# Batch norm moved into the last attention head, and the output projection mixed per tile in the feed-forward block

## The edit

The edges' ticks move from 34..228 to 26..200. The block between the attention and the feed-forward block is gone. The gather of the node sums, their division, the mean, the squares and the scale of the batch norm are now issued in the ticks of the last head; the mean is taken about the mean of the first tile. For the first four tiles the first three pairs of heads of the output projection are computed at the end of the attention block; the rest of the projection stands in the feed-forward block, tile by tile, with the residual add, the statistics, the normalisation and the transposes. Two of the ten tiles are turned to columns between the convolution's matmuls. The number of expert weight buffers goes from five to four, and the first shares its memory with the projection's weights.

```diff
-        FIRST_TICK, LAST_TICK = 34, 228
+        FIRST_TICK, LAST_TICK = 26, 200
         TICK_OF = [FIRST_TICK + g * (LAST_TICK - FIRST_TICK) // (NG - 1) for g in range(NG)]
-        TICKS = max(MH * NU + 14, LAST_TICK + 13)
+        LAST_PUT = LAST_TICK + 11
+        AT_DIVIDE, AT_CENTRE, AT_MEAN, AT_SQUARE, AT_VAR = (LAST_PUT + i for i in (6, 8, 9, 9, 11))
+        MIXED = 4
+        AT_PARTIAL, AT_MIX = MH * NU + 1, MH * NU + 2
+        AT_MOMENTS = AT_VAR + NT + 1
+        AT_DEVIATION, AT_SCALED = AT_MOMENTS + 1, AT_MOMENTS + 3
+        TICKS = MH * NU + 14
...
 # SyncE
+                        if tick == FIRST_TICK:
+                            sp.wait_ge(s_v, NT)
+                            sp.wait_ge(s_q, len(QK))
+                            sp.wait_ge(s_ctc, 2)
+                            sp.dma_start(w_o, a["wo_t"].rearrange("(k p) o -> p k o", p=P)).then_inc(s_wo, 16)
+                        if tick == LAST_PUT + 1:
+                            sp.wait_ge(s_wide, NG)
+                            sp.wait_ge(s_acc, NC)
+                            sp.wait_ge(s_pv, (MH - 2) * NU)
+                            sp.wait_ge(s_xpad, 1)
+                            sp.dma_start(x1[0:LAST, NT - 1, :], a["x"][(NT - 1) * P:N, :]).then_inc(s_xin, 16)
...
 # GpSimd, behind the gathers of the edges
+                    pool.wait_ge(s_sum, NG)
+                    for b in range(2):
+                        pool.wait_ge(s_put[b], 16 * GH * len(range(b, NG, 2)))
+                    pool.wait_ge(s_acc, NC)
+                    pool.memset(x1[:, NT - 1, :], 0.0).then_inc(s_xpad, 1)
+                    for t in range(NT):
+                        pool.indirect_dma_start(got[t].rearrange("p h j -> p (h j)"), None, acc_table,
+                                                bass.IndirectOffsetOnAxis(ap=last_i[:, t:t + 1], axis=0)).then_inc(s_node[t], 16)
...
 # VectorE, in the order of one tick
+                        if 0 <= tick - AT_DIVIDE < NT:
+                            divide(tick - AT_DIVIDE)
+                        if 0 <= tick - AT_CENTRE < NT:
+                            centre(tick - AT_CENTRE)
+                        if 0 <= tick - AT_MIX < MIXED:
+                            add_mixed(tick - AT_MIX)
+                        if tick == AT_MOMENTS:
+                            moments()
+                        if tick == AT_SCALED:
+                            scales()
                         for pair in range(MH // 2):
                             end = (2 * pair + 2) * NU
                             if tick == end + 5:
                                 invert(pair)
                             if end + 11 <= tick < end + 14:
                                 normalise(pair, tick - end - 11)
+                        for t in range(NT):
+                            if tick == AT_SCALED + t:
+                                add_node(t)
...
+                    def add_node(t):
+                        step(dve.tensor_tensor(node[t], node[t], by_node_head(scale_bn), ALU.mult))
+                        if t == 0:
+                            dve.wait_ge(s_xin, 16 * 4)
+                        step(dve.tensor_tensor(by_node_head(x1[:, t, :]), by_node_head(x1[:, t, :]), node[t], ALU.add))
+                        if t >= MIXED:
+                            step(dve.tensor_tensor(x1[:, t, :], x1[:, t, :], mean, ALU.add))
...
 # ScalarE
+                        if 0 <= tick - AT_SQUARE < NT:
+                            squares(tick - AT_SQUARE)
+                        if tick == AT_DEVIATION:
+                            act.wait_ge(s_mom, 1)
+                            act.activation(scale_bn, spare, ACT.Sqrt).then_inc(s_dev, 1)
...
 # TensorE
+                        if tick == AT_DIVIDE + 1:
+                            sum_first()
+                        if 0 <= tick - AT_MEAN < NT:
+                            sum_nodes(tick - AT_MEAN)
+                        if 0 <= tick - AT_VAR < NT:
+                            sum_squares(tick - AT_VAR)
+                        if 0 <= tick - AT_PARTIAL < MIXED:
+                            mix_three(tick - AT_PARTIAL)
...
 # feed-forward block
-            XW, XB = 5, 4
-            w_x = [sb(f"w_x{b}", [P, 2 * EW + HT]) for b in range(XW)]
+            XW, XB = 4, 4
+            w_x = [w_keep] + [sb(f"w_x{b}", [P, 2 * EW + HT]) for b in range(1, XW)]
...
+                    def mix(t):
+                        if t >= 3:
+                            pe.wait_ge(s_x, t - 2)
+                        bank = up[3 + t % 3][:]
+                        for k in range(KT - 1 if t < MIXED else 0, KT):
+                            ins = pe.matmul(bank, att_out[:, k, t * P:(t + 1) * P], w_o[:, k, :], start=(k == (KT - 1 if t < MIXED else 0)),
+                                            stop=(k == KT - 1))
+                        ins.then_inc(s_m, 1)
...
-                    for t in range(NT):
-                        dve.tensor_scalar(yn[:, t, :], x1[:, t, :], mv[:, t, 0:1], rstd[:, t:t + 1],
-                                          ALU.subtract, ALU.mult).then_inc(s_yn, 1)
-                        if t >= 1:
-                            to_columns(t - 1)
-                    to_columns(NT - 1)
-                    for n in range(GATES_AT + 2):
+                    for t in range(NT + 3):
+                        if t < NT:
+                            dve.wait_ge(s_m, t + 1)
+                            dve.tensor_tensor(x1[:, t, :], x1[:, t, :], up[3 + t % 3][:], ALU.add).then_inc(s_x, 1)
+                            dve.wait_ge(s_x, t + 1)
+                            dve.bn_stats(stats[:, t, :], x1[:, t, :]).then_inc(s_xs, 1)
+                            dve.wait_ge(s_xs, t + 1)
+                            dve.bn_aggr(mv[:, t, :], stats[:, t, :]).then_inc(s_xv, 1)
+                        if 0 <= t - 1 < NT:
+                            u = t - 1
+                            dve.wait_ge(s_xd, u + 1)
+                            dve.reciprocal(rstd[:, u:u + 1], std[:, u:u + 1]).then_inc(s_xr, 1)
+                            dve.wait_ge(s_xr, u + 1)
+                            dve.tensor_scalar(yn[:, u, :], x1[:, u, :], mv[:, u, 0:1], rstd[:, u:u + 1],
+                                              ALU.subtract, ALU.mult).then_inc(s_yn, 1)
+                        if t == 4 or t == 7:
+                            split_conv(t // 7)
+                        if 0 <= t - 3 < NT:
+                            to_columns(t - 3)
```

More of the change, by code:

```diff
@@ L93, in layer @@
         ones = keep("ones", [P, P])
+        ones_r = keep("ones_r", [1, P], F32R)
         x1 = keep("x1", [P, NT, D])
         eps_ln = keep("eps_ln", [P, 1])
-        mv_x1 = keep("mv_x1", [P, NT, 2])
+        att_rc = keep("att_rc", [P, KT, HALO])
+        att_out = att_rc[:, :, 0:NP]
+        w_keep = keep("w_keep", [P, 2 * KT * HID + HT])
+        w_o = w_keep[:, 0:KT * D].rearrange("p (k o) -> p k o", k=KT)
         gat = ExitStack()
@@ L482, in layer @@
             v_now = [sb(f"v_now{b}", [P, NT, 2 * MD]) for b in range(NS)]
-            k_f, q_f = ([sb(f"{name}_f{b}", [P, 512]) for b in range(2)] for name in ("k", "q"))
+            kq_f = sb("kq_f", [P, 4, 512])
+            k_f, q_f = ([kq_f[:, 2 * i + b, :] for b in range(2)] for i in range(2))
             k_two = sb("k_two", [P, N])
             q_two = sb("q_two", [P, NP])
-            v_f = [f[:] for f in k_f]
+            v_f = k_f
             prob = sb("prob", [P, 3, 512])
@@ L507, in layer @@
             mine_t = in_x1(4).rearrange("p (c e) -> p c e", c=NB)
+            got = [feats[t // NB][:, t % NB, 0:GH * (GC + 1)].rearrange("p (h j) -> p h j", h=GH) for t in range(NT)]
+            node = [g[:, :, 0:GC] for g in got]
+            square = [feats[3][:, b, 0:D] for b in range(2)]
+            centre_of, mean, scale_bn, spare = (feats[f][:, 2 + b, 0:D] for f in (2, 3) for b in range(2))
             ksum, b_v = in_x1(5), in_x1(6)
-            inverse = x1_flat[:, 7 * NB * P:7 * NB * P + NP]
+            inverse = kq_f[:].rearrange("p i n -> p (i n)")[:, 0:NP]
+            rec_flat_all, v_flat = (t[:].rearrange("p a b -> p (a b)") for t in (rec_all, v_now[2]))
+            bias, shift_b = (rec_flat_all[:, i * D:(i + 1) * D] for i in range(2))
+            gamma, shift_a = (v_flat[:, i * D:(i + 1) * D] for i in range(2))
+            shift_row = [k_one[2][0:1, i * D:(i + 1) * D] for i in range(2)]
+            node_weight = sb("node_weight", [P, 2, GH])
             other = sb("other", [P, NB, WD])
@@ L594, in layer @@
             s_e = sem("dve_edge_steps")
+            s_wo = sem("wo_loaded")
+            s_bnc = sem("batch_norm_constants_loaded")
+            s_xpad = sem("x_padded_again")
+            s_xin = sem("x_loaded_again")
+            s_node = [sem(f"sums_of_tile_{t}_gathered") for t in range(NT)]
+            s_div = sem("node_tile_divided")
+            s_first = sem("first_tile_summed")
+            s_cen = sem("node_tile_centred")
```

(137 more changed lines are left out.)

180 lines of the change are left out of this document (35 added, 145 removed).

## The program it belongs to

```python
xn = layernorm(x)
# graph attention: messages summed by target node, then batch norm over all nodes
out = segment_sum(h[src] * ex, dst) / (denom + 1e-16) + bias
gnn = (out - out.mean(0)) / sqrt(out.var(0) + 1e-5) * gamma + beta
# full attention: eight heads of 64
att = softmax(relu(q) @ relu(k).T / (k_sum + 1e-6)) @ v
mix = att @ Wo.T + bo
x = x + gnn + mix
# feed-forward: the layer-normed rows go through convolutions, a router and ten experts
y = layernorm(x)
x = x + layernorm(y + experts(y, gates(router_conv(y))) + shared_conv(y)) * ln_g + ln_b
```

## Baseline

| | |
|---|---|
| time, median of 3 runs | 1479.44 us (1474.54 to 1503.26) |
| time of the profiled execution | 1472.25 us |
| its span | 1470.4 us |
| TensorE matmul busy | 1204.8 us (82% of the span) |
| VectorE busy | 833.7 us (57%) |
| GpSimd busy | 513.6 us (35%) |
| ScalarE busy | 338.2 us (23%) |
| granted TensorE clock, mean | 0.902 |
| busy from 600 to 750 us: TensorE, VectorE | 143.01 us, 120.04 us of 150 |
| busy from 899 to 1028 us: TensorE, VectorE | 65.75 us, 90.76 us of 129 |

### One profiled run, no edit

How to read it: one execution, slowest core, us unless ns; L and a number is a source line. 1 busy time by engine, 2 the same in 40 slices (tenths; PEclk the granted TensorE clock), 3 DMA queues, 4 the chain that set the end, 5 groups by cost and what they waited for, 6 DMA issues and landing times. The chain is left out here.

```text
span 1470.4 us, 18354 instructions
## 1 busy us (share of the span) xinstructions
PE 1204.8 (82%) x6416; PEld 764.9 (52%) x6416; DVE 833.7 (57%) x1922; ACT 338.2 (23%) x708; POOL 513.6 (35%) x522
## 2 busy tenths in 40 slices
PE   1928898898999999999999991933999899999910
PEld 1513343354565656565565660412887788666600
DVE  7994365343778778887878761868001310333345
ACT  0101220233233332424233330022111100233310
POOL 2006777775343433444333422444000027111100
PEclk9968999898899999999999995975999999999965
DMA  9401331425646546665555765203211335588633
GB/s 359 163 23 42 85 88 60 94 45 145 152 129 173 158 130 158 177 171 138 148 134 151 133 114 172 58 0 77 62 43 28 38 121 192 162 289 306 243 106 110
DMA packets 128835, 190.30 MB, mean 129 GB/s; under 512 B 41917, under 2 KB 85613, under 8 KB 124729
## 3 DMA queue, kind: packets, MB, share of 16 engines
q1 hardware_dynamic: 100824, 119.28, 27.6%
q0 software_dynamic: 27344, 68.82, 18.1%
q10 hardware_dynamic: 576, 1.05, 0.2%
HBM read 148.11 MB, written 48.55 MB: 134 GB/s over the span
## 5 line engine op out<-in xcount | busy, mean ns | idle before, releaser
L1043 PE MATMUL summed<-prob,v_now 128*128 128x512 f32 (+1 forms) x480 | 235.8, 575 | 0.2
L704 POOL DMA_INDIRECT rec_table<-rec,row_i x167 | 168.8, 1011 | 159.6 <-issue 159.6
L1030 PE MATMUL logits_mn<-q_twice,k_both 128*128 128x512 f32 (+1 forms) x240 | 170.5, 711 | 0.4 <-ACT prob L918 0.4
L918 ACT ACTIVATE prob<-logits_mn 128x512 f32<-128x512 f32 (+1 forms) x240 | 125.2, 526 | 191.4 <-PE logits_mn L1031 189.3
L717 POOL DMA_INDIRECT feat_c<-feature_table,row_i x104 | 106.1, 1020 | 151.7 <-PE acc_ps L1077 127.3
L717 POOL DMA_INDIRECT xn_t<-feature_table,row_i x104 | 104.4, 1004 | 152.0 <-PE acc_ps L1077 127.4
L761 DVE TENSOR_REDUCE part_max<-logits_nm 128x1 f32<-128x512 f32 x150 | 102.8, 685 | 71.5 <-PE logits_nm L1006 71.5
L1557 PE MATMUL up<-yn_t_hi,w_hi 128*128 128x512 f32 (+1 forms) x360 | 129.7, 360 | 2.9 <-DVE w_lo L1756 2.9
L1557 PE MATMUL up<-yn_t_lo,w_hi 128*128 128x512 f32 (+1 forms) x360 | 129.0, 358 | 0.0
L1557 PE MATMUL up<-yn_t_hi,w_lo 128*128 128x512 f32 (+1 forms) x360 | 128.8, 358 | 0.0
L1006 PE MATMUL logits_nm<-k_both,q_twice 64*128 64x512 f32 (+1 forms) x226 | 96.5, 454 | 31.5 <-DVE part_max L761 23.7
(11 more groups left out here) (315 smaller groups left out, 2047.9 us busy)
## 6 DMA issues: line engine op xcount, KB each, us to landing
w_x<-in_experts SPq DMA_DIRECT2D x29, 1025.0 KB, 7.8
acc_table<-rec SPq DMA_DIRECT2D x208, 64.5 KB, 3.0
tok<-token_table SPq DMA_DIRECT2D x29, 256.0 KB, 7.9
q_two<-q_table SPq DMA_DIRECT2D x16, 320.0 KB
token_table<-in_x SPq DMA_DIRECT2D x2, 2500.0 KB, 17.9
k_two<-k_table SPq DMA_DIRECT2D x16, 312.5 KB
x<-in_x SPq DMA_DIRECT2D x6, 768.0 KB, 6.4
w_f<-in_sh_w SPq DMA_DIRECT2D x6, 768.0 KB, 5.1
```

Source lines behind the costliest of these rows:

```text
L704: pool.indirect_dma_start(rec_table, bass.IndirectOffsetOnAxis(ap=row_i[:, c:c + 1], axis=0), rec[:, c, :], None, bounds_check=P * NC - 1, ...
L918: act.activation(prob[0:rows(m), k % 3, 0:n], logits_mn[k % 2][0:rows(m), 0:n], ACT.Exp).then_inc(s_pr, 1)
L1030: pe.matmul(logits_mn[k % 2][0:rows(m), 0:n], k_both[b][:, cols], q_twice[b][:, at:at + n], start=True, stop=False)
L1043: pe.matmul(summed[:, 0:n], v_now[h % NS][0:rows(m), m, :], prob[0:rows(m), k % 3, 0:n], start=(m == 0), stop=(m == NT - 1)).then_inc(s_pv, 1)
```

## On the chip

Change in run time: +3.6%.

The kernel got slower: 1533.79 us, median of 4 runs (1520.81 to 1535.30), beside 1478.50 us for the kernel before. The ratio is 1.0364, with a 95% interval of 1.0291 to 1.0437. Ratios and intervals here leave out runs more than 1.5% above the fastest of the same kernel; medians hold all runs.

The account below looks back on a forecast made before the run. TensorE was taken as nearly always busy in attention, with the gain in the 143.4 us behind it. Attention ending near 919 us, normalisation near 952 (954 with barrier) and convolution near 987, 41 us earlier, gave 1435 us, range 1405 to 1464.

Parts of the forecast that it names:

- denser edges and the square root's table: Attention phase: a term of 5 us for the closer edge batches and loading the square root's table.
- The wait for the first edge features: Attention phase: features still land at 352.3 us, so a wait of about 15 us, 11 more than before.
- The batch norm's sums: Attention phase: node sums and squares add 18.4 us of matmuls, about 19 with the first tile's own sum.
- The stage behind the attention: Last attention product to first convolution matmul: from near 919 to near 987 us, the convolution beginning 41 us earlier than before.
- The later stages: From the convolution on: length kept; four expert buffers instead of five cost at most a few us.
- The way that I named as the strongest against me: Batch-norm chain falls behind the last head, TensorE waits, expert prefetch is lost: eats the 41 us, about 1472 us.

## Looking back

### Why the prediction was wrong

I forecast 1435 us and the kernel took 1533.79. The main cause is the closer edge ticks: with the ticks at 26..200 alone the kernel before takes 1580.96 us (one run) instead of 1472.50. Started as early but at the old spacing (26..220) it takes 1498.10, a ratio of 1.0106. With the edge ticks of the kernel after put back to 34..228, and its batch norm therefore behind the last head, it takes 1445.97 us, a ratio of 0.9805 (0.9724 to 0.9885): the fastest kernel measured.

- The step that failed is the 5 us for "denser edges and the square root's table". With the ticks alone moved, the attention phase grew by 111.0 us (711.5 against 600.5). 9.1 of them are the first batch's longer wait, which leaves some 102 where the term said 5. I had reasoned that matmuls moved about cost their own time, and forgot that TensorE and VectorE hand each other work in every unit. The edge steps of VectorE gather in the same ticks, the row maximum behind them comes late, and TensorE waits: 57.1 us for row maxima instead of 17.7, the first batch's wait left out.
- Idle time was less than half of it. 49.8 us of the 111.0 are idle, 61.2 are the same matmuls at a lower clock, 0.86 instead of 0.95 in the mean. No term of the sum held the clock. With the two levels 1.2 and 2.4 GHz, 0.95 of 600.5 us means 60 us at the lower one, and 0.86 of 711.5 us means 199. The page "TensorE: Matmul & The Clock Gate" of the Trainium skill, in its section "HAM oscillation — how this bites in real kernels", prices such time at half of what is spent at the lower clock; an estimate by it is half of 139 us, 70 us. This case's trace agrees roughly, with 61.2.
- That the cause is where the steps fall, and not how much VectorE has to do, was shown by moving one step's lag from 4 to 5 in the kernel after: the same work at the same spacing took 1475.89 us, 57.9 less, with 12.9 us of waits for maxima in units 40 to 200 instead of 50.5 and a clock of 0.91 instead of 0.84. With gaps of three and four in strict turn, so that no tick holds three steps, the edge ticks alone took 1542.80 us instead of 1580.96. The same later step at the old spacing cost 0.7% (1484.94 us, ratio 1.0070), although 51 ticks instead of 30 then hold two steps. A third step in a tick is only part of it: of the 57.1 us of waits, 33.4 stand behind three steps run since the maximum before and 19.8 behind two, and without any third step the gaps in turn still cost 65 us (1542.80 against 1477.51 for the kernel before, run beside it). How the rest divides between the two-step ticks and the clock was not measured apart.
- The wait for the first edge features was about right: 15 us, 11 more than before, was forecast, and TensorE waited 13.6 us instead of 4.5 with the ticks alone moved, 12.5 in the kernel after (VectorE's own wait for them, on which the forecast was built, only went from 4.2 to 7.1).
- The batch norm's sums were about right: I had 19 us for them, and their 42 matmuls are busy for 21.7. The attention phase is 29.6 us longer with the batch norm in it than with the edge ticks alone (741.1 against 711.5); 22.5 of that lie behind unit 200, where the sums run (81.5 against 59.0), and 7.1 ahead of them, at a lower clock there (0.80 instead of 0.84 up to unit 40, 0.84 instead of 0.85 from there to unit 200).
- The stage behind the attention came out nearly as drawn. I forecast 68 us from the last product to the first convolution matmul (919 to 987), and it took 63.5 instead of 143.3. The later stages kept their length: 443.7 us instead of 442.6, four expert buffers instead of five included.
- The way that I named as the strongest against me, a batch-norm chain that falls behind the last head, did not happen: the sums waited 1.9 us for the first tile and the scores 2.4 us for ScalarE.

The trace before held part of the warning. Its ten gaps of three ticks took 10.0 us in the mean from spread to spread, its 41 gaps of four 10.3: a shorter gap in ticks bought almost no time. It did not show the size: by these gaps the 30 and 21 of the closer ticks would take 516 us (an estimate from these two means), and with the ticks alone moved they took 599.

### What to carry to other kernels

When work is laid out in ticks across engines that run in order, list which steps of several batches fall on the same tick before you change the spacing; lags that lie a multiple of the new gap apart pile up, and here moving one lag by one tick took back 57.9 us. Price a wait of TensorE by what the clock does behind it as well as by its length. And look first at what the gaps that the trace already has cost, not at the mean over a stage.

### What the runs showed of the hardware that I had not expected

TensorE can stay at the lower clock although the trace shows it busy without a break. In the profiled execution of the kernel before with its edges at 26..220, these two stretches lie ahead of the first edge batch:

```profile
284.00:320.00 36.00, 36.00 (x54) 15.15 (x53) 8.18 (x11) 9.73 (x15) 27.58 (x28) 0.50 0.08 13
320.00:354.00 34.00, 34.00 (x52) 14.67 (x52) 8.25 (x11) 5.24 (x11) 13.08 (x13) 0.50 0.20 43
```

TensorE shows as busy for all 70 us, at 0.50. The same 284 to 320 us in the kernel before ran at 0.96, with 94 matmuls instead of 54:

```profile
284.00:320.00 36.00, 36.00 (x94) 16.11 (x93) 15.04 (x20) 14.14 (x22) 27.76 (x28) 0.96 0.24 50
```

Both executions came to 284 us at the lower clock (0.50 from 275 to 284 us); why one rose and the other did not, these runs don't show. The page "TensorE: Matmul & The Clock Gate" of the Trainium skill says, in its section "What's actually happening", that activity releases the throttle; here 70 us of it did not, and the measurement decides (a matmul's busy time is modelled in the trace, so short gaps inside may be hidden). The time of a run goes with its mean clock too: the fastest of 14 runs of the kernel before on one chip took 1458.53 us at 0.911, another 1479.23 us at 0.894.
